# Graph-network kernel: a chunk's 128 one-hot columns begin at its first destination node instead of at the window that holds it

## The diff under test

The start of a chunk's columns is no longer a multiple of 128 but its first destination node, `base`. For the sums, the constant row of column numbers is kept twice, side by side, and read from an offset, so that one-hot column j belongs to the node whose place in its own window is j; the chunk's 128 columns then cover [base, base + 128), which is the rows from `base & 127` on of the first window and the rows below it of the second. The sum of the chunk is added to the two windows under two masks (`from_row`, `below_row`). For the x[dst] term the three bf16 parts of the two windows are mixed by the same masks into one tile `mixed`, and the 24 matmuls read that. The loop over further windows is taken only by chunks whose destinations span 128 nodes or more. The relational layers' split of the loop into two places is dropped for the one function of the message layers. Some index constants move into the gather buffers, in use before the first gather.

```diff
@@ windows of a chunk, every engine @@
+        def window(node):
+            return (node >> (P.bit_length() - 1)).with_bounds(min_val=0, max_val=NW - 1)
+        def row_of(base):
+            return (base & (P - 1)).with_bounds(min_val=0, max_val=P - 1)
+        def second(base):
+            return (window(base) + 1).with_bounds(min_val=1, max_val=NW - 1)
@@ gpsimd @@
+            pool.wait_ge(setup_dve, 1)
@@ scalar: msg_ahead @@
-                with act.If(w0 < w1):
-                    with act.Fori(0, w1 - w0) as x:
+                with act.If(base + (P - 1) < end):
+                    with act.Fori(0, window(end) - window(base)) as x:
...
-                act.activation(apart[:, :, :], at, ACT.Abs, bias=minus_place[:, 0:1]).then_inc(M["apart_made"], 1)
+                act.activation(apart[:, :, :], at, ACT.Abs,
+                               bias=minus_turned[:, ds(row_of(base), 1)]).then_inc(M["apart_made"], 1)
@@ tensor: msg_ahead @@
-                with pe.If(w0 < w1):
-                    with pe.Fori(w0, w1) as w:
-                        k = pe.snap(visits_a, min_val=0)
-                        pe.wait_ge(M["xa_built"], k + 2)
-                        expand(pre[q], x_hotT, w + 1, False).then_inc(M["xa_used"], 1)
-                        pe.reg_add(visits_a, visits_a, 1)
-                pe.wait_ge(M["hotT_built"], n + 2)
-                expand(pre[q], hotT[q], w0, True).then_inc(M["pre_done"], 1)
+                with pe.If(window(base) < window(end)):
+                    with pe.If(base + (P - 1) < end):
+                        with pe.Fori(window(base), window(end)) as w:
...
+                    pe.wait_ge(mixed_made, n + 1)
+                    pe.wait_ge(M["hotT_built"], n + 2)
+                    expand(pre[q], hotT[q], lambda k: mixed[:, k * D:(k + 1) * D], True).then_inc(M["pre_done"], 1)
+                with pe.Else():
+                    pe.wait_ge(M["hotT_built"], n + 2)
+                    expand(pre[q], hotT[q], lambda k: rows_at(window(base), k), True).then_inc(M["pre_done"], 1)
@@ tensor: sums_cycle @@
-                    with pe.If(w0 < w1):
-                        with pe.Fori(w0, w1):
+                    with pe.If(base + (P - 1) < end):
+                        with pe.Fori(window(base), window(end)):
@@ vector @@
-            cols = col_ps[:, 0:P].unsqueeze(1).to_broadcast([P, TILES, P])
+            def cols(base=None):
+                at = slice(0, P) if base is None else ds(P - row_of(base), P)
+                return col_ps[:, at].unsqueeze(1).to_broadcast([P, TILES, P])
...
             def add_extra(S, visits, c, n, q, base, end):
-                with dve.If(w0 < w1):
+                with dve.If(base + (P - 1) < end):
...
             def add_first(S, visits, n, q, base, end):
...
-                to = agg[:, ds(w0, 1), :].rearrange("p a d -> p (a d)")
-                nc.vector.tensor_tensor(to, to, part[:, :], ALU.add).then_inc(S["agg_added"], 1)
+                to = agg[:, ds(window(base), 1), :].rearrange("p a d -> p (a d)")
+                with dve.If(window(base) < window(end)):
+                    after = agg[:, ds(second(base), 1), :].rearrange("p a d -> p (a d)")
+                    nc.vector.scalar_tensor_tensor(to, part[:, :], from_row[:, ds(row_of(base), 1)], to,
+                                                   ALU.mult, ALU.add)
+                    nc.vector.scalar_tensor_tensor(after, part[:, :], below_row[:, ds(row_of(base), 1)], after,
+                                                   ALU.mult, ALU.add).then_inc(S["agg_added"], 1)
+                with dve.Else():
+                    nc.vector.tensor_tensor(to, to, part[:, :], ALU.add).then_inc(S["agg_added"], 1)
+
+            def mix_rows(n, base, end):
+                with dve.If(window(base) < window(end)):
+                    dve.wait_ge(M["pre_done"], n + 2)
+                    nc.vector.tensor_scalar(mixed[:, :], a3[:, ds(second(base), 1), :].rearrange("p a d -> p (a d)"),
+                                            below_row[:, ds(row_of(base), 1)], None, ALU.mult).then_inc(halves_made, 1)
+                    k = dve.snap(visits_h, min_val=0)
+                    dve.wait_ge(halves_made, k + 1)
+                    dve.reg_add(visits_h, visits_h, 1)
+                    nc.vector.scalar_tensor_tensor(mixed[:, :],
+                                                   a3[:, ds(window(base), 1), :].rearrange("p a d -> p (a d)"),
+                                                   from_row[:, ds(row_of(base), 1)], mixed[:, :],
+                                                   ALU.mult, ALU.add).then_inc(mixed_made, 1)
+                with dve.Else():
+                    dve.sem_inc(mixed_made, 1)
...
             def msg_ahead(n, m, q, c, win):
-                build_first(M, c, n, q)
+                base, end = win[0]
+                mix_rows(n, base, end)
+                build_first(M, c, n, q, base)
@@ vector: rel_cycle @@
-                    finish_extra(n - 2, t - 2, w[0], w[1])
-                    add_first(R, visits_r, n - 2, q, w[0])
+                    add_extra(R, visits_r, t - 2, n - 2, q, w[0], w[1])
+                    add_first(R, visits_r, n - 2, q, w[0], w[1])
...
-                    prepare_extra(n - 1, t - 1, w[-2], w[-1])
```

More of the change, by code:

```diff
@@ L98, in gnn_kernel @@
         extreme = sb("extreme", [PAIRS, 2, 2], I32)
-        window_range = sb("window_range", [PAIRS, 2, 2], I32)
+        wide = sb("wide", [PAIRS, 2], I32)
+        first_row = sb("first_row", [PAIRS, 2], I32)
         window_base = sb("window_base", [PAIRS, 2], F32)
@@ L110, in gnn_kernel @@
         x_relB = sb("x_relB", [P, TILES], F32)
-        col_id = sb("col_id", [P, P], I32)
-        start_id = sb("start_id", [P, NW + 1], I32)
-        minus_id = sb("minus_id", [P, NW], I32)
         one_col = sb("one_col", [P, 1], F32)
         ident_f = sb("ident_f", [P, P], F32)
-        ident_b = sb("ident_b", [P, P], BF16)
+        minus_turned = sb("minus_turned", [P, P], F32)
+        from_row = sb("from_row", [P, P], F32)
+        below_row = sb("below_row", [P, P], F32)
         eps_col = sb("eps_col", [P, 1], F32)
@@ L145, in gnn_kernel @@
         gath = sb("gath", [P, BUFFERS * TILES, D], F32)
+        before = gath[:, :, :].rearrange("p t d -> p (t d)").bitcast(I32)
+        col_id, turn_id, turned = (before[:, k * P:(k + 1) * P] for k in range(3))
+        start_id, minus_id = before[:, 3 * P:3 * P + NW + 1], before[:, 4 * P:4 * P + NW]
+        lo_id = before[:, 5 * P:5 * P + STEPS_HI]
         hot = [sb(f"hot{q}", [P, TILES, P], F32R) for q in range(2)]
@@ L172, in gnn_kernel @@
             .rearrange("p (r d) -> p r d", d=D)
+        mixed = sb("mixed", [P, 3 * D], BF16)
         picks = sb("picks", [P, NCH, CANDIDATES], BF16)
@@ L197, in gnn_kernel @@
         found = pb("found", [P, TILES * D])
-        col_ps = pb("col_ps", [P, P + STEPS_HI])
+        col_ps = pb("col_ps", [P, 2 * P + STEPS_HI])
         T_ps = [step_ps[s][:, :] for s in range(2)]
@@ L220, in gnn_kernel @@
         setup_act = sem("setup_act")
+        turned_made = sem("turned_made")
+        mixed_made = sem("mixed_made")
+        halves_made = sem("halves_made")
         ones_made = sem("ones_made")
@@ L433, in windows @@
             return nc.values_load_multi_w_load_instructions(
-                range_row[0:1, ds(2 * c, 2 * count)], engines=(eng.engine,), min_val=0, max_val=NW - 1,
+                range_row[0:1, ds(2 * c, 2 * count)], engines=(eng.engine,), min_val=0, max_val=NP - 1,
                 skip_runtime_bounds_check_because="the destinations are nodes")[1]
+        def window(node):
[4 more added lines that the diff above has]
+            return (window(base) + 1).with_bounds(min_val=1, max_val=NW - 1)
         @block.sync
@@ L520, in _ @@
                 load_attributes(q, q, q)
-            sp.wait_ge(range_made, 4)
+            sp.wait_ge(range_made, 8)
             sp.dma_start(range_dram.rearrange("(p a) b -> p (a b)", a=2),
-                         window_range[:, :, :].rearrange("p a b -> p (a b)")).then_inc(range_stored, 16)
+                         extreme[:, :, :].rearrange("p a b -> p (a b)")).then_inc(range_stored, 16)
             sp.dma_start(base_dram.rearrange("(p a) -> p a", a=2), window_base[:, :]).then_inc(range_stored, 16)
@@ L560, in _ @@
             pool.iota(start_id[:, :], [[P, NW + 1]], base=0, channel_multiplier=0).then_inc(const_pool, 1)
-            pool.iota(group_end[:, :], [[GROUP, NG]], base=GROUP, channel_multiplier=0).then_inc(const_pool, 1)
+            pool.iota(group_end[:, :], [[GN, NG]], base=GN, channel_multiplier=0).then_inc(const_pool, 1)
             pool.iota(group_id[:, :], [[1, NG]], base=0, channel_multiplier=0).then_inc(const_pool, 1)
@@ L564, in _ @@
             pool.iota(lo_id[:, :], [[CANDIDATES * P, STEPS_HI]], base=0, channel_multiplier=1).then_inc(const_pool, 1)
```

(102 more changed lines are left out.)

5 lines of the change are left out of this document (2 added, 3 removed).

## The program it belongs to

```python
dst = dst[argsort(dst)]                               # edges sorted by destination, 32 per node on average
for l in range(3):                                    # message layers
    m_in = concatenate([x[dst], x[src], edge_attr], axis=1)     # 64 + 64 + 16
    m = relu(m_in @ msg_w[l] + msg_b[l])
    agg = segment_sum(m, dst, num_segments=n)
    x = relu(concatenate([x, agg], axis=1) @ upd_w[l] + upd_b[l])
x = layernorm(x0 + x)
for r in range(2):                                    # relational layers, 8 edge types
    W = einsum('rb,bio->rio', coef[r], bases[r])
    hproj = einsum('ni,rio->rno', h, W)
    h = segment_sum(hproj[etype, src], dst, n) + h @ wself[r] + bias[r]
out = layernorm(x + h)
```

## The kernel as it stood

| | |
|---|---|
| median of 3 runs | 8829.16 us (8824.3 to 8829.7) |
| profiled execution, its own time | 8822.78 us |
| span of the profile | 8820.9 us, 217270 instructions |
| PE busy (matmuls) | 7557.4 us, 86% |
| VectorE (DVE) busy | 6520.0 us, 74% |
| GpSimd (POOL) busy | 6484.2 us, 74% |
| ScalarE (ACT) busy | 2898.1 us, 33% |

### One profiled run, no edit

One profiled execution on the slowest core, in us unless ns is written; L12 is line 12 of the kernel. 1 busy time (PEld: TensorE's weight loads), 2 busy tenths in 40 slices (PEclk: granted clock), 3 DMA queues, 4 the chain that ended last, 5 costly groups with the idle time before them and its releaser, 6 DMA issues.

```text
span 8820.9 us, 217270 instructions
## 1 busy us (share of the span) xinstructions
PE 7557.4 (86%) x68964; PEld 6015.7 (68%) x68965; DVE 6520.0 (74%) x9681; ACT 2898.1 (33%) x3746; POOL 6484.2 (74%) x6856
## 2 busy tenths in 40 slices
PE   7888888888888888888888887888888888888887
PEld 6777777767777776766667765666666666666666
DVE  7776777767777767766667767777788778888787
ACT  4443444344444434434444442111111122222222
POOL 6777777777777776777777775777777767777776
PEclk9999999999999999999999998888999888888888
DMA  4333333323333333333333331222212211111111
GB/s 95 74 72 71 73 72 73 71 68 73 72 74 72 73 71 74 73 75 77 76 78 72 78 77 35 43 43 42 43 38 39 43 38 35 35 35 35 35 34 33
DMA packets 716479, 527.48 MB, mean 60 GB/s; under 512 B 315407, under 2 KB 518260, under 8 KB 716246
## 3 DMA queue, kind: packets, MB, share of 16 engines
q0 software_dynamic: 218880, 224.57, 13.9%
q1 hardware_dynamic: 455494, 267.27, 12.1%
q10 hardware_dynamic: 41970, 33.78, 1.2%
HBM read 490.74 MB, written 32.62 MB: 59 GB/s over the span
## 4 chain that ended last, share of the span: by engine, by line
POOL 43%; PE 26%; issue 20%; DVE 4%; DVEq 2%; DMA 2%; ACT 1%; POOLq 0%; ACTq 0%; SPq 0%
POOL gath L572 43%; PE found L849 15%; PE pre L865 3%; PE sums L840 3%; PE pre L832 3%; DVEq L433 1%; PE x_sums L840 1%; PE step_ps L987 1%; DMA gath<-rel_table,idx 1%; DVE picked L1090 1%; PE pre L902 1%; DVE hot L1110 0%; DVE mask L1083 0%; DMA gath<-msg_table,idx 0%; DMA row<-row_dram 0%
## 5 line engine op out<-in xcount | busy, mean ns | idle before, releaser
L572 POOL DMA_INDIRECT gath<-msg_table,idx x4104 | 3888.9, 948 | 1396.1 <-issue 1291.6
L849 PE MATMUL found<-b,mask 128*128 128x256 bf16 x38220 | 4474.1, 279 | 454.9 <-DVE picked L1090 430.7
L849 PEld LDWEIGHTS found<-b,mask 128*128 128x128 bf16 x38220 | 3799.3, 102 | 1459.4 <-issue 615.9
L572 POOL DMA_INDIRECT gath<-rel_table,idx x2736 | 2589.9, 947 | 918.4 <-issue 904.1
L1083 DVE TENSOR_TENSOR mask<-col_ps,row 128x1664 bf16<-128x1664 f32 x982 | 1849.7, 1884 | 222.4 <-DMA row<-row_dram 221.3
L1110 DVE TENSOR_TENSOR hot<-col_ps,dst_rel 128x1024 fp32r<-128x1024 f32 x980 | 1190.9, 1215 | 13.8 <-PE sums L840 13.4
L840 PEld LDWEIGHTS sums<-m,hot 128*128 128x128 f32 x7840 | 994.6, 199 | 302.1 <-issue 195.9
L840 PE MATMUL sums<-m,hot 128*128 128x128 f32 x7840 | 1108.4, 286 | 65.4 <-issue 40.4
L865 PE MATMUL pre<-w_e_diag,attr 128*128 (+1 forms) x1176 | 716.0, 693 | 405.2 <-issue 375.1
L622 ACT ACTIVATE apart<-places,minus_place 128x1024 bf16<-128x1024 int16 x588 | 675.3, 1148 | 1003.9 <-DMA places<-place_dram 844.0
L787 ACT ACTIVATE pre<-gath 128x512 f32 (+1 forms) x392 | 235.8, 601 | 1884.4 <-SPq L494 1095.0
(11 more groups left out here) (156 smaller groups left out, 4593.8 us busy)
## 6 DMA issues: line engine op xcount, KB each, us to landing
places<-place_dram SPq DMA_DIRECT2D x588, 256.0 KB
gath<-msg_table,idx POOLq DMA_INDIRECT x4104
row<-row_dram SPq DMA_DIRECT2D x982, 64.0 KB
gath<-rel_table,idx POOLq DMA_INDIRECT x2736
attr<-in_edge_attr SPq DMA_DIRECT2D x588, 64.0 KB
rel_table<-rel_buffer ACTq DMA_DIRECT2D x98, 256.0 KB
idx<-in_src SPq DMA_DIRECT2D x584, 4.0 KB
idx<-rel_sb SPq DMA_DIRECT2D x392, 4.0 KB
```

The source lines that it names most:

```text
L572: pool.indirect_dma_start(gath[:, b * TILES + u, :], None, table, bass.IndirectOffsetOnAxis(ap=idx[b][:, u:u + 1], axis=0)).then_inc(S["ga ...
L849: last = nc.tensor.matmul(found[:, 0:wins * D], mask[q][:, i, :], b3[:, k, CANDIDATES * i:CANDIDATES * i + wins, :].rearrange("p w d -> p ...
```

## Expected

The prediction took GpSimd's stream of gathers as the bound. From 8829 us it took 55 (some 50 of stalls in the message rounds, a few at the ends of rounds), for about 8774 us, range 8745 to 8818.

## Timing with the edit

The edit hardly moved the run time (-0.45%).

The kernel after takes 8788.32 us (median; 8779.41 to 8791.74) against 8826.96 us for the kernel before on the same chip: a ratio of 0.9955, with a 95% interval of 0.9943 to 0.9968. That is 38.6 us, or 0.4%, less. The profiled executions have spans of 8777.6 and 8820.9 us, 43.3 us apart; the one of the kernel after (8779.4 us) is the fastest of its six, so the traces show a little more than the medians.

The account below looks back on a forecast made before the run.

Parts of the forecast that it names:

- What sets the end: All rounds: GpSimd's gather stream bounds the kernel, 8675 of 8821 us, about 8.9 us a chunk, whatever the other engines do.
- Where the gain comes from: Message rounds: only GpSimd's stalls where group updates and crossings add up, 72 us, are on the path; relational rounds nothing.
- How much of the waits goes: Message rounds: faster catching up removes some two thirds of 72 us, 50 us, and a few more at ends of rounds.
- The step that missed: VectorE: the added branches, the mixing and the masked adds fall on it, and it has spare time; no size given.
- The work removed off the path: Two-window chunks: 4 to 5 us saved in each of 240 crossings, over 1000 us, nearly all off the path.
- The strongest way to the other side: VectorE and TensorE: branches and register arithmetic cost over 1.5 us every chunk, stalls double, about 8900 us; slower, chance 0.04.

## Review

### Why the prediction was right, and where a term was off

**What sets the end: right, with a term too wide.** The prediction took the stream of GpSimd's gathers as the bound, 7 for a chunk of 1.27 us each, in spite of a busy share of 74%. With the extra pass left out in four of the five rounds the kernel took 8819.5 us against 8821.1 (ratio 0.9998, interval 0.9988 to 1.0008), though VectorE had 362 us less to do. The 1.27 us hold 159 us of "issue" time that is the start of the five rounds; within the stream a gather takes 0.947 us on the mean and 0.305 us pass ahead of the next, 1.25 us or 8.8 us for a chunk.

**Where the gain comes from: right, and it is the main cause.** The change is faster by 38.6 us (8826.96 to 8788.32) because GpSimd waits less for a free buffer in the third message layer: 71 us of long waits became 30. There three steps of a group update (the layer norm and two parts of the relational tables) stand within six chunks, at six points of the layer (not seven; the last group's stand at its end). For these six chunks the kernel before needed 83 to 90 us and the kernel after 80 to 83, where their gathers take 53; the ring of four buffers holds 35 us of gathers. A two-window chunk among them or just behind came on top. With the extra pass left out in this layer alone, the six chunks took 76 us, the long waits fell to 3 us and the kernel took 8749.3 us, 72 less than the 8821.1 of before (ratio 0.992).

**How much of the waits goes: the term that was a little large.** The prediction had two thirds of 72 us, about 50, and a few more at the ends of rounds, for 8774 us. The traces show 42 us, and 3 at the starts of rounds. The step that missed is that the added branches, the mixing and the masked adds fall on VectorE, which has spare time. VectorE has spare time on the average, but only the time counts in which the kernel runs behind the gathers after a group update. There, with the extra pass left out in the third layer alone, VectorE waited 0.69 us in a chunk for TensorE (5.5 us in 8 chunks), and that was all its spare time. The change adds 0.29 us of work (47.81 against 45.47 us in 8 chunks) and 0.70 us of idle time around its own instructions. The sum, 0.99 us, is 0.3 more than there was to spare, and the chunk went from 7.06 to 7.37 us. TensorE, which the prediction left out at this step, has 0.25 us more of idle time in a chunk that no wait explains (4.5 against 2.5 us in 8 chunks); its code takes new branches too. Which of the two engines sets the 7.37 us isn't shown. The extra pass left out gave 72 us, and the change, which puts the mixing and the masked adds in its place, gave 39: these 33 us are what the replacement costs in all, by the difference of the two gains.

**The work removed off the path: overestimated.** The prediction had 4 to 5 us in each of 240 two-window chunks, over 1000 us, hidden behind the gathers. With 4 gathers for a chunk in place of 7, in which the gathers no longer set the pace, the change is worth 334 us (8288.0 to 7954.3, one execution each). The distance of 12 us that the prediction read on VectorE did fall, from 11.8 to 7.2 us, but it was the wrong measure, and so was the 5.9 us of a plain chunk: VectorE stood waiting in the first and caught up with TensorE in the second, and the plain distance rose from 6.5 to 7.4 us when there was nothing left to catch up. TensorE, busy for 1442 of a message layer's 1592 us, is the engine to count on: 48 two-window chunks of 1.7 us less make 82 us, and the layer became 84 us shorter. The two relational layers together became 92 us shorter, 1 us for each of their 96 two-window chunks; why it is less there wasn't tried. In the kernel before, the second one-hot matrix of these layers is built ahead, which would fit.

**The strongest way to the other side: the direction was there, the size was not.** It was that branches and register arithmetic cost over 1.5 us in every chunk. Against the kernel without the extra pass the whole change costs 0.3 us in a chunk that runs behind. Of the idle time after the reduce of the sums, 0.13 us went when the branch behind it was taken out and both masked adds were always made: VectorE idled 0.39 us in place of 0.52. That run took 8794.7 us (ratio to before 0.997, interval 0.9959 to 0.9982, against 0.9955 for the change), so taking the branch away by doing more adds gains nothing. The Trainium skill (Advanced Engine Details and Errata, Control Flow Timing) has a compare-and-branch at about 108 ns; the 0.13 us are near it, though this run also changed which offsets are worked out. How the other 0.23 us divide between the arithmetic of offsets and the rest wasn't tried.

### What to carry to other kernels

An engine at 74% busy can be the bound: add the gap ahead of each of its instructions before you look for the critical engine elsewhere. Work removed off such a stream is worth only the places where the stream waits, so list those waits one by one, less the ordinary gap, and ask what stands just before each. The distance between two uses of a buffer, read on one engine, is no cost of that chunk while the engine waits for another or catches up with it: take the mean over a whole period (here four chunks, one of them with two windows), and look which engine is busy throughout.

### What the runs showed of the hardware

A gather of 128 rows of 256 bytes held GpSimd for 944 or 947 ns (the median of a run) and left 0.305 us ahead of the next. The mean is 947 to 949 ns in all seven traces, with 7 gathers for a chunk as with 4. The longer 949 with 7 gathers is in the profiled execution with the extra pass left out in the third layer; 6840 gathers of 2 ns more are 15 us, and that execution took 8762.4 us where the other three took 8748.6 to 8749.7. The Trainium skill (Perfetto Trace Analysis, DMA Instruction — SWDGE (GPSIMD)) says that the profile's end of such an instruction is the end of writing its descriptors and not of moving the data; no run here tells the two apart, but a duration that hardly changes between 7 and 4 gathers for a chunk is in keeping with it.

On VectorE, with offsets from registers and a branch behind a wait for its own result, the next instruction starts 0.80 us after that result's instruction in place of 0.43, although neither operand is larger. Reading the row of column numbers in PSUM at an offset that differs from chunk to chunk, on the other hand, hardly changed the duration: `hot` takes 1219 ns on the mean for 1215. Only the idle time ahead of it grew, from none to 0.17 us (median).
